# Where the attention denominators of a two-layer block are inverted

### What does this kernel compute?

```python
scores = jnp.where(causal, jnp.einsum('bqhd,bkhd->bhqk', Q, K) / math.sqrt(D_K), -jnp.inf)
attn = jax.nn.softmax(scores, axis=-1)
out = jnp.einsum('bhqk,bkhd->bqhd', attn, V).reshape(Bx, Sx, N_HEADS * D_K)
return out @ W_o
...
num = jnp.einsum('bhtf,bhtfd->bhtd', phi_q, kv_cum)
den = jnp.einsum('bhtf,bhtf->bht', phi_q, jnp.cumsum(phi_k, axis=2))[..., None] + EPS
y = (num / den).transpose(0, 2, 1, 3).reshape(b, t, HEADS * HD)
return y @ Wo.T
...
x = x + _layernorm(attention(_layernorm(x)))      # in both layers, then the feed-forward part
```

### Which lines change?

Each attention now loads the denominators of batches 0 to 6 into a resident tile `dens`, after unit 29 of its 32; VectorE inverts them and SyncE stores the inverses. In the softmax attention VectorE does so after all its other work; in the linear attention one inversion, with the addition of EPS before it, stands after steps 3, 5, 7 and 9 of unit 30 and after steps 1, 3 and 5 of unit 31, and the last three stores follow those of unit 31. A mixing stage loads, inverts and stores batch 7 only, and the first two groups' inverses are loaded on ScalarE's queue.

```diff
@@ -135,6 +138,17 @@
 
         self.sums_dram = nc.dram_tensor("sums", [z.B * z.H * 32, z.S], F32, kind="Internal").ap()
         self.inv_dram = nc.dram_tensor("reciprocals", [z.B * z.H, z.S], F32, kind="Internal").ap()
+
+
+def denominators(z, m, b):
+
+    heads = m.sums_dram.rearrange("(h k) t -> h k t", k=32)
+    return heads[z.H * b:z.H * (b + 1), z.DK, :].rearrange("h (s t) -> h s t", t=P)
+
+
+def inverses(z, m, b):
+
+    return m.inv_dram[bass.ts(b, z.H), :].rearrange("h (s t) -> (h s) t", t=P)
 
 
 def sems(nc, *names):
@@ -794,6 +808,8 @@
         stored = sm("stored0", "stored1")
         st_ready, p_ready, masked, pv_done, o_taken = sm("st_ready", "p_ready", "masked", "pv_done", "o_taken")
         opened, = sm("opened")
+        sums_loaded, padded, inverted = sm("sums_loaded", "padded", "inverted")
+        inverses_stored = m.inverses_stored[0 if softmax else 1]
         LOADED, OPENED = 16 * 7, 16 * 13
         STORED = 16
         assert SRING <= 3
@@ -814,6 +830,8 @@
 
         OPERAND = slice(0, STACK + 2 if softmax else STACK)
 
+        HALF = (z.EARLY + 1) // 2
+
         def live_from(s):
 
             return min(at for kt, at, q, w in steps[s][1])
@@ -830,13 +848,24 @@
                     eng.wait_ge(m.values_stored[u], z.V_STORED * ALL)
                     eng.wait_ge(m.parts_stored[u], z.PARTS_STORED * ALL)
 
-        def all_units(eng, unit):
+        def all_units(eng, unit, between=None, late=None):
 
             with eng.Fori(0, ROUNDS) as i:
                 for r in range(RING):
                     unit(RING * i + r, r, i, True, True)
+            if between:
+                between()
             unit(UNITS - 2, 0, ROUNDS, True, False)
+            if late:
+                late()
             unit(UNITS - 1, 1, ROUNDS, False, False)
+
+        def invert(dve, b):
+            dve.wait_ge(sums_loaded, 16 * z.EARLY)
+            if not softmax:
+                dve.tensor_scalar(m.dens[:, b, :], m.dens[:, b, :], EPS, None, ALU.add).then_inc(padded, 1)
+                dve.wait_ge(padded, b + 1)
+            dve.reciprocal(m.dens[:, b, :], m.dens[:, b, :]).then_inc(inverted, 1)
 
         @block.sync
         def _(sp):
@@ -869,6 +898,17 @@
                 if softmax and ahead:
                     load_rows(n + 1, (r + 1) % RING)
                 store(n, 1)
+
+            def load_sums():
+                for h in range(2):
+                    sp.wait_ge(stored[h], STORED * (z.UPB * z.EARLY + 1))
+                for b in range(z.EARLY):
+                    sp.dma_start(m.dens[:, b, :], denominators(z, m, b)).then_inc(sums_loaded, 16)
+
+            def store_inverses():
+                for b in range(z.EARLY if softmax else HALF):
+                    sp.wait_ge(inverted, b + 1)
+                    sp.dma_start(inverses(z, m, b), m.dens[:, b, :]).then_inc(inverses_stored, 16)
 
             sp.sem_inc(loaded[0], LOADED)
             if not first:
@@ -881,7 +921,11 @@
             if softmax:
                 load_rows(0, 0)
                 await_stores(sp)
-            all_units(sp, unit)
+            all_units(sp, unit, load_sums, store_inverses)
+            if not softmax:
+                for b in range(HALF, z.EARLY):
+                    sp.wait_ge(inverted, b + 1)
+                    sp.dma_start(inverses(z, m, b), m.dens[:, b, :]).then_inc(inverses_stored, 16)
             for h in range(2):
                 sp.wait_ge(stored[h], STORED * (UNITS + 1))
 
@@ -973,6 +1017,10 @@
                         dve.scalar_tensor_tensor(out=p[s % SLOTS][:, 3, cols], in0=bank, scalar=1.0 / z.DK,
                                                  in1=twin[s % 2][:, cols], op0=ALU.mult, op1=ALU.mult
                                                  ).then_inc(d_ready, 1)
+                        if not far and ahead and s % 2 and s // 2 - 1 in range(HALF):
+                            invert(dve, s // 2 - 1)
+                        if not ahead and s % 2 and HALF + s // 2 < z.EARLY:
+                            invert(dve, HALF + s // 2)
 
                 all_units(dve, unit)
                 return
@@ -1016,6 +1064,8 @@
                 maxima(n + 2, 0, EARLY)
             maxima(UNITS - 1, EARLY, CP)
             largest(UNITS - 1, (rows_loaded, ROWS_LOADED * (UNITS - 1)))
+            for b in range(z.EARLY):
+                invert(dve, b)
 
         @block.tensor
         def _(pe):
@@ -1119,15 +1169,15 @@
             return [ctx.enter_context(nc.sbuf_tensor(f"{tag}_{name}{u}", shape, dt)) for u in range(2)]
 
         num, inv, att = sb("num", [P, DC, z.GT]), sb("inv", [P, DC, z.GT]), sb("att", [P, DC, z.GT])
-        dens = ctx.enter_context(nc.sbuf_tensor(f"{tag}_dens", [P, z.B, P], F32))
         raw, mv, sd, rs = sb("raw", [P, G, 6]), sb("mv", [P, G, 2]), sb("sd", [P, G]), sb("rs", [P, G])
         moved = sb("moved", [P, G])
         loaded = sems(nc, f"{tag}_loaded0", f"{tag}_loaded1")
-        dens_loaded = sems(nc, f"{tag}_dens_loaded0", f"{tag}_dens_loaded1")
-        inv_stored = sems(nc, f"{tag}_inv_stored0", f"{tag}_inv_stored1")
-        (padded, inverted, att_ready, y_ready, raw_done, mv_ready, sd_ready, rs_ready,
+        inverses_stored = m.inverses_stored[0 if den_eps is None else 1]
+        last_sums = ctx.enter_context(nc.sbuf_tensor(f"{tag}_final", [P, P], F32))
+        final = last_sums[:, :]
+        (last_loaded, last_stored, padded, inverted, att_ready, y_ready, raw_done, mv_ready, sd_ready, rs_ready,
          moved_ready, shift_ready, added) = sems(nc, *[f"{tag}_{x}" for x in (
-             "padded", "inverted", "att_ready", "y_ready", "raw_done", "mv_ready",
+             "last_loaded", "last_stored", "padded", "inverted", "att_ready", "y_ready", "raw_done", "mv_ready",
              "sd_ready", "rs_ready", "moved_ready", "shift_ready", "added")])
         if flipped is not None:
             raw2, mv2, sd2, rs2 = sb("raw2", [P, G, 6]), sb("mv2", [P, G, 2]), sb("sd2", [P, G]), sb("rs2", [P, G])
@@ -1144,17 +1194,15 @@
         def banks(u):
             return [m.psum[:, 2 * u + t // 2, (t % 2) * z.D:(t % 2 + 1) * z.D] for t in range(G)]
 
+        def load_inv(eng, i, u):
+            for c in range(DC):
+                rows = m.inv_dram[bass.ds(z.H * i + HPC * c, HPC), u * z.GT:(u + 1) * z.GT]
+                eng.dma_start(inv[u][:, c, :], rows.unsqueeze(0).to_broadcast([z.DK, HPC, z.GT])
+                              ).then_inc(loaded[u], 16)
+
         @block.sync
         def _(sp):
             heads = m.sums_dram.rearrange("(h k) t -> h k t", k=32)
-            def load_dens(b):
-                src = heads[z.H * b:z.H * (b + 1), z.DK, :].rearrange("h (s t) -> h s t", t=P)
-                sp.dma_start(dens[:, b, :], src).then_inc(dens_loaded[b % 2], 16)
-
-            def store(b, e):
-                sp.wait_ge(inverted, b + 1)
-                sp.dma_start(m.inv_dram[bass.ts(b, z.H), :].rearrange("h (s t) -> (h s) t", t=P),
-                             dens[:, bass.ds(b, 1), :]).then_inc(inv_stored[e], 16)
 
             def load_num(i, u):
                 sp.wait_ge(att_ready, 2 * i + u + 1)
@@ -1162,54 +1210,33 @@
                     src = heads[bass.ds(z.H * i + HPC * c, HPC), 0:z.DK, u * z.GT:(u + 1) * z.GT]
                     sp.dma_start(num[u][:, c, :], src.rearrange("h d t -> d h t")).then_inc(loaded[u], 16)
 
-            def load_inv(i, u):
-                for c in range(DC):
-                    rows = m.inv_dram[bass.ds(z.H * i + HPC * c, HPC), u * z.GT:(u + 1) * z.GT]
-                    sp.dma_start(inv[u][:, c, :], rows.unsqueeze(0).to_broadcast([z.DK, HPC, z.GT])
-                                 ).then_inc(loaded[u], 16)
-
-            def batch(k, e, more):
-                if more:
-                    store(2 * k + e + 1, 1 - e)
-                sp.wait_ge(inv_stored[e], 16 * k + 16)
+            def batch(i):
                 for u in range(2):
-                    load_num(2 * k + e, u)
-                    load_inv(2 * k + e, u)
-
-            load_dens(0)
+                    load_num(i, u)
+                    load_inv(sp, i, u)
+
             for u in range(2):
                 load_num(0, u)
-            store(0, 0)
-            for b in range(1, z.B):
-                load_dens(b)
-            sp.wait_ge(inv_stored[0], 16)
-            for u in range(2):
-                load_inv(0, u)
-            store(1, 1)
-            batch(0, 1, True)
-            with sp.Fori(1, z.B // 2 - 1) as k:
-                for e in range(2):
-                    batch(k, e, True)
-            for e in range(2):
-                batch(z.B // 2 - 1, e, e == 0)
+            sp.dma_start(final, denominators(z, m, z.EARLY)).then_inc(last_loaded, 16)
+            sp.wait_ge(inverses_stored, 16 * z.EARLY)
+            batch(1)
+            sp.wait_ge(inverted, 1)
+            sp.dma_start(inverses(z, m, z.EARLY), final).then_inc(last_stored, 16)
+            with sp.Fori(2, z.B - 1) as i:
+                batch(i)
```

(25 more changed lines are left out.)

### What does the profiler show before the change?

The page is one execution under the profiler, slowest core; times in us unless marked ns, Lnnn a source line. Parts: engine busy times, 40 slices in busy tenths (PEclk is TensorE's granted clock), DMA queues, the critical chain, the costliest instruction groups (busy, mean ns, idle before and its releaser), DMA issues. The chain is left out here.

```text
span 2810.2 us, 57154 instructions
## 1 busy us (share of the span) xinstructions
PE 2453.4 (87%) x15239; PEld 1160.4 (41%) x15239; DVE 2196.9 (78%) x5740; ACT 1769.2 (63%) x2700; POOL 561.3 (20%) x644
## 2 busy tenths in 40 slices
PE   5887999999999999678999997994999999996756
PEld 3442333333333333254666665653233333333545
DVE  6897989898989999286777767996666676666968
ACT  2452666666666666317777756884787888873546
POOL 1453111111111111240000000222222222222300
PEclk9996999999999999799999998997999999998979
DMA  5985353535453533360000002555877777764503
GB/s 178 282 274 136 76 103 85 104 84 103 85 103 85 104 84 83 96 170 1 0 0 0 0 0 76 179 186 177 161 143 145 149 140 145 142 136 117 152 1 119
DMA packets 224106, 309.46 MB, mean 110 GB/s; under 512 B 32416, under 2 KB 170352, under 8 KB 211952
## 3 DMA queue, kind: packets, MB, share of 16 engines
q1 hardware_dynamic: 223616, 307.47, 45.4%
q10 hardware_dynamic: 432, 1.31, 0.2%
HBM read 181.29 MB, written 126.88 MB: 110 GB/s over the span
## 5 line engine op out<-in xcount | busy, mean ns | idle before, releaser
L941 ACT ACTIVATE a_p<-psum 128x1024 f32<-128x1024 f32 (+1 forms) x640 | 567.3, 942 | 304.3 <-PE psum L1039 304.1
L941 ACT ACTIVATE b_p<-psum 128x512 f32<-128x512 f32 (+2 forms) x640 | 444.2, 750 | 148.3 <-PE psum L1039 145.3
L993 DVE CUSTOM_DVE_ANT_0 a_dump<-psum,a_bias 128x128 bf16<-128x128 f32 (+3 forms) x1024 | 447.0, 488 | 59.5 <-PE psum L1028 51.9
L991 DVE TENSOR_REDUCE a_peak<-psum 128x1 f32<-128x512 f32 x512 | 334.3, 687 | 25.0 <-PE psum L1028 21.9
L970 DVE COPY b_twin<-psum 128x512 f32<-128x512 f32 (+1 forms) x320 | 203.7, 636 | 168.3 <-PE psum L1039 164.9
L1039 PE MATMUL psum<-b_qs,b_ks 96*128 96x512 bf16 (+3 forms) x1536 | 307.9, 330 | 31.2 <-DMA b_vs<-values 31.2
L1055 PE MATMUL psum<-b_p,b_vs 128*32 128x512 f32 (+3 forms) x3072 | 314.7, 497 | 6.3 <-POOL b_p L913 6.2
L913 POOL TENSOR_SCALAR_AFFINE_SELECT a_p<-a_p 128x512 f32<-128x512 f32 x256 | 162.3, 634 | 754.2 <-ACT a_p L941 742.4
L1028 PE MATMUL psum<-a_ks,a_qs 96*128 96x128 bf16 (+2 forms) x1008 | 274.5, 333 | 27.1 <-DMA a_vs<-values 18.6
L913 POOL TENSOR_SCALAR_AFFINE_SELECT b_p<-b_p 128x512 f32<-128x512 f32 x256 | 159.4, 634 | 444.4 <-DVE b_p L973 433.2
L1039 PE MATMUL psum<-a_qs,a_ks 98*128 98x512 bf16 x1008 | 234.8, 328 | 9.8 <-DMA a_qs<-a_rows 3.8
(11 more groups left out here) (197 smaller groups left out, 3652.5 us busy)
## 6 DMA issues: line engine op xcount, KB each, us to landing
qk_parts<-l_parts SPq DMA_DIRECT2D x96, 256.0 KB, 3.1
qk_parts<-g_parts SPq DMA_DIRECT2D x96, 256.0 KB, 2.8
values<-l_vx SPq DMA_DIRECT2D x64, 256.0 KB, 3.3
sums<-a_osb SPq DMA_DIRECT2D x64, 256.0 KB, 2.3
m_num<-sums SPq DMA_DIRECT2D x64, 256.0 KB, 3.8
m_inv<-reciprocals SPq DMA_DIRECT2D x64, 256.0 KB, 4.5
values<-g_vx SPq DMA_DIRECT2D x64, 256.0 KB, 3.0
sums<-b_osb SPq DMA_DIRECT2D x64, 256.0 KB, 2.3
```

The lines of the kernel that those rows point to most:

```text
L941: act.activation(p[s % SLOTS][:, 2 * k:2 * k + heads, cols], m.psum[:, at:at + heads, cols], ACT.Exp if softmax else ACT.Square, scale=z.D ...
L991: last = dve.tensor_reduce(dst, piece, AX.X, ALU.max)
L993: last = dve.tensor_tensor_reduce(dump[c % SRING][:, at:at + w], piece, bias[:, 512 - w:], 1.0, NEG, ALU.add, ALU.max, dst)
```

### How fast was the old version?

| what | before |
|---|---|
| device time, median of three (lowest, highest) | 2815.23 us (2811.05, 2816.77) |
| span of the profiled execution | 2810.2 us |
| busy: TensorE, VectorE, ScalarE, GpSimd | 2453.4, 2196.9, 1769.2, 561.3 us |
| VectorE idle before its first reciprocal of the first mixing stage | 37.28 us |
| VectorE busy in the linear attention, 2480 to 2500 us | 13.85 of 20 us |
| TensorE busy there | 19.83 of 20 us |
| DMA in the first mixing stage, 1180 to 1190 us | 216 GB/s, granted clock 0.80 |
| `m_num`, `m_inv` loads, each 256 KB, median from issue to landing | 3.8 us, 4.5 us |

### What happened to the run time?

Change in run time: -0.17%.

The change made the kernel a little faster: 2808.04 us median (17 runs) against 2813.5 us for the kernel before, run beside it; the ratio is 0.9983 with a 95% interval of 0.9975 to 0.9990. By that ratio it is 4.8 us less, with 2.8 to 7.0 us as the interval; the two medians themselves lie 5.5 us apart.

The account below looks back on a forecast made before the run. The prediction took the mixing stages, after their openings, to be paced by DMA and VectorE as before. Saving 12 us there and losing 4 us in the linear attention gave 8 us: 2807 us, between 2800 and 2812.

Parts of the forecast that it names:

- Faster by over 0.2%: Whole kernel: outcome class holding the forecast 2807 us, 0.3% faster; chance 0.66.
- the class that was given 0.28: Whole kernel: time within 0.2% of the kernel before; chance 0.28.
- The opening of the stages: Both mixing stages: first product 7.5 us after the stage opens instead of 13.5 and 13.8 us; 6 us saved per stage.
- The saving stays: Rest of both mixing stages: paced by DMA and VectorE as before, so 12 us saved for both remains.
- The new work in the softmax attention is free: Softmax attention: inversions cost nothing, since VectorE had been idle for 37 us before the first mixing stage.
- The hold: Linear attention: first inversion waits about 3 us for all seven loads, landing near 2531; 2.5 us lost.
- the other inversions: Linear attention: the six inversions after the first lose 1.5 us together.
- the case on the other side: Linear attention hold reaches 12 us or more, TensorE loses clock, DMA returns only 3 us a stage: about 2822 us.
- the likeliest one: Whole kernel: 12 us saved in the mixing stages less 4 us lost in the linear attention, giving 2807 us.

### Why was the prediction near in time and off in one term?

The forecast was 2807 us, 8 us faster, between 2800 and 2812 us; 2808.04 us was measured, 4.8 us (2.8 to 7.0) faster than before in runs beside it. "Faster by over 0.2%" was held the likeliest, with 0.66; the measured 0.17% is on the near side of that bound, in the class that was given 0.28.

**What the outcome is made of.** The main cause of the gain is that GpSimd's first product in each mixing stage no longer waits for load, reciprocal, store and broadcast load one after the other: it starts 7.2 and 7.5 us after the stage's first load instead of 13.5 and 13.8 us. The main cause of the gain being small is a hold in the linear attention: VectorE waits 4.73 us for denominators that haven't landed, TensorE idles 4.16 us behind it and then runs 4.5 us at a mean granted clock of 0.62. Moving the same inversions a few steps later removed the hold and took the kernel to 2802.38 us, 0.9964 (0.9950 to 0.9977) of before, where the change as made stood at 0.9983. The change made in the softmax attention and the first mixing stage alone gave 0.9979 (0.9968 to 0.9989), and in the linear attention and the second mixing stage alone 1.0005 (0.9996 to 1.0015): all of the gain that can be told from noise comes from the first half, and the second pays for itself and no more.

**The opening of the stages, right.** The forecast was a product 7.5 us after the stage opens, 6 us saved each; 7.2 and 7.5 us, 6.3 us each, were measured. Its make-up was wrong, though. It took the first group's 1 MB at the stage's sustained 216 GB/s, 4.9 us. In the trace both groups' eight loads, 2 MB on two queues, run together, so the first group had to share; and from 1170 to 1176 us DMA moved 278 GB/s, so the 216 GB/s that the forecast called near the limit left room. The `m_inv` loads issued by ScalarE in the first stage took 6.9 us to land (median of four) where the median of all had been 4.5 us. The two errors cancelled, and that is luck. The Trainium skill, "DMA: Bandwidth & Descriptors", Rules for kernel authors, says that issuing from several engines gives no bandwidth, only issue time, since they share the same DMA engines; the loads that share and land late agree with that.

**The saving stays, right.** The forecast was that what follows is paced as before. Over the whole of the first mixing stage 7.3 us are saved, over the second 6.7 us, each a mean over traces of kernels with and without it.

**The new work in the softmax attention is free, right.** VectorE's reciprocals there, 5.78 us in all, fell into its idle end, and in a trace with the change in this half only the attention took 896.7 us against 897.1 before.

**The hold, the term that failed.** The mechanism was forecast and the size was not: a hold of 3 us and 2.5 us lost for it, 1.5 us for the other inversions, 4 us together. Measured was 6.15 us: the end of the linear attention, from a copy in the third step of unit 29 to the attention's last copy, took 55.55 us instead of 49.40 us on VectorE. With the wait left in and every inversion moved behind the last step the cost was 5.17 us; with the inversions in the two units and no wait it was 0.92 us. So the hold cost twice what was forecast, and the inversions less. Two things made it so. The first was the length of the wait. The forecast had the first load issued near 2524 us and VectorE at the wait 3.5 us later; measured, VectorE was there 2.2 us after the first issue. The time from the first issue to the last landing was as forecast, 6.94 us against 7 us, so VectorE stood 4.73 us and not 3 us. That the loads took 5.11 us to issue and not 4.4 us isn't the reason: in the kernel with the second half alone they took 4.45 us, and the wait was 5.26 us. The second was the clock. The sum treated lost TensorE time as its idle time only, while the matmuls behind the idle time ran 1.57 us longer at the lower clock. The forecast named the clock, but in the case on the other side, not in the likeliest one. With 6.15 us in place of 4 us the forecast's own sum is 5.9 us faster, inside the measured interval.

**What stays open.** The stretches of the traces sum to more than the medians show: 7.3 + 6.7 - 6.15 = 7.9 us against 4.8 us (2.8 to 7.0). For the kernel with the later inversions it is 7.3 + 6.7 - 0.9 = 13.1 us against 10.1 us (6.5 to 14.1), which the interval holds. The six traces also differ where the change does nothing: from the first `t_zt` of the last pass to the end they take 80.4 to 83.5 us, and the softmax attention varies by 5.6 us, so a mean of two traces of a stage is no better than that. Whether the some 3 us are chance or a small cost elsewhere isn't settled. Also open is how the 6.3 us saved at each opening divide between inverses that are ready and the second queue that loads them: no run changed one of them alone. As an estimate, behind the four numerator loads on SyncE's queue the first inverse would have been issued 2.8 us later, the time which those four took. The cost of the wait alone comes from a single execution.

### What carries over to other kernels?

Work that is moved into another engine's idle time is free only if its operands are there: look up when the load can be issued, how long the issues take one after another (seven loads of 64 KB: 4.5 to 5.2 us, the last landing 6.9 to 7.5 us after the first issue) and when the last lands, and put the consumer behind that. Where an engine in a tight pipeline waits on a fresh load, its wait, and the work put behind that wait, pass to TensorE less the slack (4.73 us of wait and 1.1 us of inversion became 4.16 us of idle TensorE), and the granted clock then adds more (1.57 us). When a change consists of two like halves, time each half by itself: here one was all of the gain and the other hid a loss that a move of a few steps gave back.

### What did the runs show of the hardware that had not been expected?

**A VectorE instruction as long as GpSimd's.** The addition of EPS to 128 x 128 denominators takes 0.23 us in the attention, and took 2.40 us in the second mixing stage. It started with a GpSimd product and ended 0.08 us after it; in the three other kernels with the new second stage it took 2.36 to 2.40 us, beside a product too. The reciprocal of the same tile took its usual 0.95 us beside a product in the first mixing stage, so not every VectorE instruction is held (timelines of VectorE and GpSimd, after):

```profile
1178.93 2.34 POOL L1291 TENSOR_TENSOR m_att<-m_num,m_inv 128x1024 f32<-128x1024 f32 x1 [1.12 <-DMA m_num<-sums]
1178.98 0.95 DVE L1239 RECIPROCAL m_final<-m_final 128x128 f32<-128x128 f32 x1 [39.31 <-DMA m_final<-sums]
...
2577.70 2.34 POOL L1291 TENSOR_TENSOR m_att<-m_num,m_inv 128x1024 f32<-128x1024 f32 x1 [1.67 <-DMA m_inv<-reciprocals]
...
2577.72 2.40 DVE L1237 TENSOR_SCALAR m_final<-m_final 128x128 f32<-128x128 f32 x1 [17.52 <-DMA m_final<-sums]
2580.16 0.95 DVE L1239 RECIPROCAL m_final<-m_final 128x128 f32<-128x128 f32 x1
```

The Trainium skill, "SBUF — State Buffer", SBUF: two separate sides, says that GpSimd and a VectorE instruction in a mode that uses two ports share one pair of ports, that whichever starts first holds it for its whole instruction, and that the other waits. The 2.40 us agree, if the addition ran in such a mode, which no trace here shows. It cost nothing here, as the inverse of batch 7 is wanted much later.

**The same attention in two lengths.** The softmax attention took 896.7 to 897.8 us in three traces and 901.3 to 902.3 us in three, with the change on both sides; the kernel with the linear half alone, whose softmax attention is as before, is among the long ones. The difference goes with the granted clock in its first part: between 260 and 400 us it is 0.97 in each of the three short ones and 0.94 to 0.96 in the three long ones (busy time by stretch; before, with 0.97, then after, with 0.94):

```profile
260.00:400.00 140.00, 130.60 (x914) 47.90 (x913) 120.76 (x402) 92.07 (x108) 23.59 (x38) 0.97 0.45 90
```

```profile
260.00:400.00 140.00, 130.07 (x880) 47.06 (x880) 117.30 (x383) 89.69 (x106) 22.79 (x36) 0.94 0.46 91
```

5 us is as much as the whole effect of this change, so a comparison of two spans would have said little.
